# First splits and rotary table on VectorE, shorter tap tables, single constant products in new places, new step orders

## The diff under test

- `wqkvlo0` to `wqkvlo2` and `tables0` move from GpSimd's list to VectorE's; each split and each table gets a semaphore of its own, as do the three hidden tiles of the MLP.
- The power table has 64 instants instead of 128 (`DOUBLINGS` 6 instead of 7). The coefficients get a second set, multiplied by the 64th power, and each group of taps is made by two products, each for 64 rows.
- `warmup` issues one product instead of four, in 64 places instead of 12: 37 of them up to `qproj1`, the others between the steps of attention and MLP up to the end. It waits for the exponentials of the scores issued before it.
- VectorE starts the doublings ahead of the first statistics; its two pad fills move behind; GpSimd's fills are spread between its powers.
- All five lists of steps are in a new order.

```diff
-DOUBLINGS = 7
-WARM = 4
+DOUBLINGS = 6
+HALFSPAN = 1 << DOUBLINGS
...
 PE_ORDER = """
-warmup0 warmup1 warmup2 warmup3 warmup4 taps0 fwda0 tspec0 tspec1 warmup5 backa0 warmup6 fwdb0 warmup7 tin0 warmup8
-qproj0 kproj0 tin1 tbias0 kproj1 backb0 qproj1 warmup9 warmup10 fwda1 tq0 tk0 warmup11 score0 backa1 vproj0 tpe0 tpo0
...
-tq15 tpo14 score15 tpe14 valo14 vale14 mt6 tpo15 tout14 tpe15 valo15 vale15 wout14 tout15 wout15 upa6 upb6 upc6 down6
-mt7 upa7 upb7 upc7 down7
+warmup0 warmup1 warmup2 warmup3 warmup4 warmup5 warmup6 warmup7 warmup8 warmup9 warmup10 warmup11 warmup12 warmup13
+warmup14 warmup15 warmup16 taps0 warmup17 warmup18 tspec0 fwda0 tspec1 warmup19 backa0 warmup20 warmup21 warmup22
+warmup23 warmup24 warmup25 warmup26 warmup27 fwdb0 warmup28 warmup29 tin0 warmup30 warmup31 warmup32 qproj0 kproj0
+warmup33 warmup34 tin1 tbias0 warmup35 qproj1 fwda1 backb0 kproj1 tk0 warmup36 tq0 vproj0 score0 fwdb1 backa1 tpe0
+tpo0 tin2 vale0 valo0 vproj1 tk1 tin3 kproj2 tq1 warmup37 qproj2 score1 vproj2 backb1 tpo1 warmup38 tpe1 warmup39
+valo1 vale1 tout0 warmup40 warmup41 qproj3 kproj3 wout0 tk2 tq2 tout1 score2 wout1 vproj3 warmup42 tpo2 tin4 tpe2
...
+tpo15 vale15 valo15 wout14 tout15 warmup57 wout15 upc6 upa6 upb6 warmup58 warmup59 down6 warmup60 mt7 warmup61
+warmup62 warmup63 upa7 upb7 upc7 down7
 """
...
+            def odd_scores_free():
+                need(pe, odd_exp, issued["score"])
 
             def warmup(n):
                 if n == 0:
                     pe.wait_ge(init_done, 1)
-                for k in range(WARM):
-                    nc.tensor.matmul(p_s[0:2 * HEADS, 512:512 + 2 * P], minus_half[:, :],
-                                     minus_half[:, 0:1].broadcast_to([P, 2 * P]), start=True, stop=True)
+                odd_scores_free()
+                nc.tensor.matmul(p_s[0:2 * HEADS, 512:512 + 2 * P], minus_half[:, :],
+                                 minus_half[:, 0:1].broadcast_to([P, 2 * P]), start=True, stop=True)
 
             def taps(s):
                 t_low_free()
                 pe.wait_ge(grown, DOUBLINGS + 1)
-                pe.wait_ge(spread_done, 1)
+                pe.wait_ge(spread_done, 2)
                 pe.wait_ge(ident_in, 16 * 2)
                 for g in range(GROUPS):
-                    nc.tensor.matmul(p_t[:, g * TAPS * CHANNELS:(g + 1) * TAPS * CHANNELS], waves[:, g, :],
-                                     spread[:, g, :, :].rearrange("p a c -> p (a c)"), start=(g == 0), stop=True, skip_group_check=True)
...
+                    for u in range(2):
+                        nc.tensor.matmul(p_t[u * HALFSPAN:(u + 1) * HALFSPAN, g * TAPS * CHANNELS:(g + 1) * TAPS * CHANNELS],
+                                         waves[:, g, 0:HALFSPAN], spread[:, u, g, :, :].rearrange("p a c -> p (a c)"),
+                                         start=(g == 0), stop=True, skip_group_check=True)
...
 DVE_ORDER = """
-params0 ystat0 init0 grow0 grow1 grow2 grow3 grow4 grow5 grow6 factors0 ystat1 own0 cmula0 cadda0 nextspan0 cmulq0
-ystat2 conva0 zstat0 lo0 cmulb0 rotq0 rotk0 lo1 sumsq0 clamp0 ystat3 rotk1 biases0 rotq1 sumsq1 clamp1 convb0 cmula1
...
+params0 init0 grow0 grow1 grow2 grow3 grow4 grow5 factors0 scatter0 scatter1 ystat0 own0 init1 cmula0 cadda0 nextspan0
+init2 ystat1 conva0 zstat0 cmulq0 ystat2 wqkvlo0 wqkvlo1 cmulb0 lo0 tables0 ystat3 rotq0 sumsq0 clamp0 lo1 wqkvlo2
...
+        def low_part(eng, nc_eng, n):
+            l, part = n // 3, n % 3
+            eng.wait_ge(w_hi, l + 1)
+            cols = slice(part * INNER, (part + 1) * INNER)
+            nc_eng.tensor_tensor(wqkv[:, 1, l, cols], wqkv_in[:, cols], wqkv[:, 0, l, cols].bitcast(F32),
+                                 ALU.subtract).then_inc(w_lo[n], 1)
+
+        def table(eng, nc_eng, l):
+            eng.wait_ge(rope_in, 16 * 2)
+            if l == LAYERS - 1:
+                eng.wait_ge(tab_done[0], 1)
+            nc_eng.tensor_tensor(tab[:, l], rope, scl[:, l, :].unsqueeze(1).broadcast_to([P, BLKS, 4 * DH]),
+                                 ALU.mult).then_inc(tab_done[l], 1)
```

More of the change, by code:

```diff
@@ L62 @@
+shift_in6 shift_v4 shift_in7 mlp_in1 shift_v5 shift_in8 shift_in9 shift_v6 mlp_in2 shift_v7 shift_v8 shift_in10
+shift_in11 mlp_in3 shift_in12 shift_v9 shift_v10 shift_in13 mlp_in4 shift_v11 shift_v12 shift_in14 mlp_in5 shift_in15
+shift_v13 shift_v14 mlp_in6 shift_v15 store4 store5 mlp_in7 store6 store7
 """
 PE_ORDER = """
[L64 to L65 removed]
@@ new lines @@
+qproj6 score5 kproj6 down0 vproj6 tpo5 mt1 warmup47 tpe5 valo5 vale5 upc1 tout4 kproj7 qproj7 upb1 upa1 wout4 warmup48
+tq6 tk6 tout5 score6 wout5 vproj7 tin8 warmup49 tpo6 warmup50 tin9 tpe6 valo6 tk7 tq7 vale6 score7 mt2 qproj8 kproj8
+vproj8 tpe7 down1 tout6 warmup51 tpo7 upa2 vale7 valo7 upc2 upb2 qproj9 wout6 kproj9 tq8 tin10 tout7 tk8 score8 down2
+vproj9 tpe8 wout7 tpo8 vale8 valo8 tin11 tq9 tk9 kproj10 qproj10 score9 vproj10 mt3 warmup52 tpo9 warmup53 tpe9 tout8
+valo9 vale9 upa3 upb3 qproj11 kproj11 vproj11 wout8 tk10 tout9 tin12 tq10 upc3 score10 wout9 vproj12 tin13 tpo10
@@ new lines @@
+warmup54 tpe10 valo10 tk11 tq11 vale10 score11 kproj12 mt4 qproj12 tout10 down3 tpo11 tpe11 valo11 vale11 upa4 upb4
+qproj13 kproj13 wout10 tk12 tout11 tq12 warmup55 upc4 score12 wout11 tpe12 vproj13 tpo12 tin14 vale12 tk13 tq13 valo12
+score13 kproj14 qproj14 down4 tpo13 mt5 vproj14 tpe13 valo13 vale13 tin15 warmup56 upa5 qproj15 kproj15 upc5 tout12
+upb5 tout13 wout12 tq14 tk14 wout13 score14 down5 vproj15 tq15 tk15 tpe14 score15 tpo14 vale14 valo14 tpe15 mt6 tout14
+tpo15 vale15 valo15 wout14 tout15 warmup57 wout15 upc6 upa6 upb6 warmup58 warmup59 down6 warmup60 mt7 warmup61
@@ L90 @@
-expo15 expe15 mhi6 cpo15 cpe15 cout14 cout15 ga6 gb6 gc6 mhi7 ga7 gb7 gc7
+gates0 ctaps0 negown0 negnext0 wqkvhi0 hi0 wonehi0 sqq0 sqk0 hi1 sqq1 sqk1 ck0 cq0 cv0 expo0 expe0 cpe0 cpo0 hi2
+wqkvhi1 hi3 ck1 sqk2 cq1 cv1 sqq2 wonehi1 expo1 expe1 cpo1 cpe1 cv2 cout0 sqq3 sqk3 ck2 cq2 cout1 expo2 expe2 cpo2 hi4
+cpe2 cq3 ck3 cv3 sqk4 expo3 sqq4 expe3 mhi0 cpo3 cpe3 cv4 hi5 gb0 gc0 ga0 sqk5 sqq5 cout2 cq4 ck4 cout3 expo4 expe4
+cpo4 cpe4 hi6 ck5 cq5 hi7 sqq6 cv5 expo5 sqk6 expe5 mhi1 cpo5 cpe5 cv6 gc1 cout4 sqk7 sqq7 gb1 ga1 cq6 ck6 cout5 expo6
@@ new lines @@
+hi8 expe6 cpo6 cpe6 ck7 cq7 cv7 hi9 mhi2 expe7 sqk8 sqq8 cv8 expo7 cout6 cpe7 cpo7 gc2 gb2 ga2 sqq9 sqk9 cq8 hi10 ck8
+cout7 expe8 expo8 cv9 cpe8 cpo8 ck9 cq9 hi11 sqq10 sqk10 expo9 expe9 cv10 cpo9 cpe9 mhi3 cout8 ga3 gb3 sqq11 sqk11
+cv11 ck10 cout9 cq10 hi12 gc3 expo10 expe10 cpo10 cv12 cpe10 hi13 ck11 cq11 mhi4 sqk12 sqq12 expo11 expe11 cpo11 cpe11
+cout10 ga4 gb4 sqq13 sqk13 ck12 cq12 cout11 gc4 expe12 expo12 cpe12 cpo12 hi14 cv13 ck13 cq13 sqk14 expo13 sqq14
+expe13 mhi5 cpo13 cpe13 cv14 hi15 ga5 sqq15 sqk15 gc5 cout12 gb5 cout13 cq14 ck14 expe14 expo14 cq15 ck15 cpe14 cv15
@@ new lines @@
+sumsq6 clamp6 recip5 norm5 hidc1 sumsq7 hidb1 clamp7 adda4 hida1 rotq7 rotk7 maxo6 adda5 maxe6 lo8 mstat2 recip6 norm6
+lo9 maxe7 mlo2 maxo7 sumsq8 clamp8 rotq8 rotk8 madd1 recip7 norm7 hidc2 hidb2 hida2 adda6 rotq9 sumsq9 clamp9 lo10
+maxe8 maxo8 madd2 rotk9 adda7 recip8 norm8 wonelo1 mstat3 lo11 maxo9 maxe9 rotk10 rotq10 sumsq10 clamp10 mlo3 recip9
+norm9 hida3 hidb3 rotq11 adda8 rotk11 sumsq11 clamp11 lo12 maxo10 maxe10 adda9 hidc3 mstat4 recip10 norm10 lo13 maxe11
+maxo11 mlo4 rotk12 sumsq12 clamp12 rotq12 madd3 recip11 norm11 hida4 hidb4 rotq13 sumsq13 clamp13 adda10 rotk13 maxe12
@@ L116 @@
-sck14 addk15 rnorm15 addq15 sck15 scq15 rest5 mrstd6 rest6 mnorm6 mrstd7 mnorm7 rest7
+init0 pads0 power1 power2 power3 power4 power5 power6 pads1 power7 power8 pads2 yrs0 pads3 ynorm0 yrs1 ynorm1 zrs0
+znorm0 yrs2 ynorm2 carried0 caddb0 yrs3 addq0 rnorm0 addk0 sck0 scq0 addq1 ynorm3 zrs1 znorm1 rnorm1 addk1 sck1 scq1
+carried1 caddb1 addk2 zrs2 rnorm2 addq2 sck2 scq2 znorm2 addq3 rnorm3 scq3 addk3 sck3 mrstd0 mnorm0 zrs3 znorm3 addk4
+rnorm4 addq4 scq4 sck4 addk5 rnorm5 sck5 addq5 scq5 wqkvlo3 wqkvlo4 mrstd1 wqkvlo5 mnorm1 addq6 addk6 rnorm6 scq6 sck6
@@ L117 @@
+rnorm7 addq7 addk7 sck7 scq7 mrstd2 mnorm2 tables1 rnorm8 addq8 addk8 scq8 sck8 addq9 rnorm9 scq9 addk9 sck9 mrstd3
+mnorm3 addk10 addq10 rnorm10 sck10 scq10 addq11 addk11 rnorm11 sck11 scq11 mrstd4 mnorm4 rest4 addk12 rnorm12 addq12
+sck12 scq12 addq13 rnorm13 addk13 sck13 scq13 mrstd5 mnorm5 rest5 addk14 addq14 rnorm14 sck14 scq14 addq15 rnorm15
+addk15 scq15 sck15 mrstd6 mnorm6 rest6 rest7 mrstd7 mnorm7
 """
@@ L250, in build_program @@
         first_back, second_back, first_added, second_added = (sem(n) for n in ("first_back", "second_back", "first_added", "second_added"))
-        w_hi, w_lo, tab_done = sem("w_hi"), sem("w_lo"), sem("tab_done")
+        w_hi = sem("w_hi")
+        w_lo = [sem(f"w_lo{n}") for n in range(3 * LAYERS)]
+        tab_done = [sem(f"tab_done{l}") for l in range(LAYERS)]
         w1_hi, w1_lo, lb_mm, b1_done = (sem(n) for n in ("w1_hi", "w1_lo", "lb_mm", "b1_done"))
@@ L269, in build_program @@
```

(92 more changed lines are left out.)

84 lines of the change are left out of this document (26 added, 58 removed).

## What the kernel has to compute

```python
def _L0_attn_ref(x, delta, alpha, beta, gamma, omega):      # x: (16, 512, 128)
    p, a = sigmoid(delta), sigmoid(alpha)
    q = 1.0 - p * a
    kernel = p * beta * exp(t * log(q))                     # t = 0 .. 511, 16 states a channel
    k = einsum('dnl,dn->dl', kernel, gamma * scale)
    return causal convolution of x with k (by FFT) + x * omega
def _layer(x, wqkv, qs, ksc, wo, lg, lb, w1, b1, w2, b2):   # twice, DIM 128, 8 heads of 64
    q, k, v = split(shift_token(x) @ wqkv, 3)
    q, k = rotary_xpos(l2norm(q) * qs, l2norm(k) * ksc)
    x = x + local_attention(q, k, v) @ wo                   # windows of 64, with the window before
    h = layernorm(shift_token(x)) * lg + lb
    a, g = split(h @ w1 + b1, 2)
    return x + (a * gelu(g)) @ w2 + b2
x = x + _L0_attn_ref(layernorm(x), ...)
x = x + _L0_ffn_ref(layernorm(x), ...)                      # both layers
```

## Where the time went without the edit

| | |
|---|---|
| time, median of 3 | 255.58 us (255.37 to 256.22) |
| span of the profiled execution, slowest core | 253.1 us (cores 249.1 to 253.1) |
| TensorE matmul busy | 228.4 us, 90% |
| GpSimd busy | 172.8 us, 68% |
| VectorE busy | 155.3 us, 61% |
| ScalarE busy | 146.4 us, 58% |
| chain that ended last | TensorE 57%, GpSimd 12%, issue 9%, ScalarE 7%, VectorE 7%, DMA 4% |
| mean granted clock, cores 0 to 7 | 0.948 to 0.968 |

### One profiled run, no edit

One profiled execution on the slowest core, in us unless ns is written; L12 is line 12 of the kernel. 1 busy time (PEld: TensorE's weight loads), 2 busy tenths in 40 slices (PEclk: granted clock), 3 DMA queues, 4 the chain that ended last, 5 costly groups with the idle time before them and its releaser, 6 DMA issues.

```text
span 253.1 us, 6610 instructions; the slowest of 8 cores (249.1 to 253.1 us)
## 1 busy us (share of the span) xinstructions
PE 228.4 (90%) x2266; PEld 181.7 (72%) x2266; DVE 155.3 (61%) x372; ACT 146.4 (58%) x330; POOL 172.8 (68%) x168
## 2 busy tenths in 40 slices
PE   8999989999899988999989999699899999898574
PEld 3399547767777767787868888487678688777564
DVE  1702827469485787948857882985479497652421
ACT  2021005117275758888787885879496868586220
POOL 1809386989969999956992994699369859960210
PEclk9977998599999999999999999999999999999955
DMA  4996300000121021003101120202001020040000
GB/s 116 233 262 169 126 10 3 0 1 5 30 51 42 12 55 29 0 13 76 26 10 45 27 50 14 53 3 51 4 3 31 19 63 1 13 108 0 15 19 21
DMA packets 13705, 11.42 MB, mean 45 GB/s; under 512 B 6845, under 2 KB 10858, under 8 KB 13674
## 3 DMA queue, kind: packets, MB, share of 16 engines
q1 hardware_dynamic: 13674, 11.00, 17.8%
HBM read 5.70 MB, written 0.52 MB: 25 GB/s over the span
## 4 chain that ended last, share of the span: by engine, by line
PE 57%; POOL 12%; issue 9%; ACT 7%; DVE 7%; DMA 4%; SPq 2%; POOLq 0%; DVEq 0%; ACTq 0%
PE p_qk L375 6%; PE p_qk L588 6%; PE p_v L375 5%; PE p_s L419 5%; POOL rn L1186 5%; PE p_small L616 4%; PE p_s L563 4%; PE p_t L375 4%; PE p_small L659 3%; ACT pS L751 3%; PE p_v L607 2%; POOL qk L1169 2%; PE p_t L579 2%; PE p_t L572 2%; PE p_t L538 2%
## 5 line engine op out<-in xcount | busy, mean ns | idle before, releaser
L1186 POOL TENSOR_TENSOR rn<-ss,minus_half 128x16 f32<-128x16 f32 x16 | 46.6, 2911 | 8.8 <-DVE ss L989 7.8
L751 ACT ACTIVATE pS<-p_s,nmax 128x128 f32<-128x128 f32 x128 | 35.8, 387 | 8.1 <-DVE nmax L993 7.7
L1169 POOL TENSOR_TENSOR qk<-t,rn 128x512 f32<-128x512 f32 x32 | 32.8, 1044 | 1.2 <-POOL rn L1186 1.0
L375 PE MATMUL p_qk<-wqkv,hT 128*128 128x512 f32 x96 | 29.0, 425 | 2.6 <-issue 2.1
L959 DVE TENSOR_TENSOR t<-p_qk,tab 128x512 f32<-128x512 f32 x32 | 21.9, 686 | 10.4 <-ACT sq L713 6.0
L1159 POOL TENSOR_TENSOR t<-t 128x512 f32<-128x512 f32 x16 | 20.5, 1280 | 8.0 <-DVE t L963 8.0
L993 DVE TENSOR_REDUCE nmax<-p_s 128x4 f32<-128x512 f32 x32 | 21.0, 685 | 7.0 <-PE p_s L563 6.9
L419 PE MATMUL p_s<-minus_half 128*16 128x256 f32 x96 | 24.1, 405 | 0.9 <-POOL minus_half L1090 0.9
L1164 POOL TENSOR_TENSOR t<-t 128x512 f32<-128x512 f32 x16 | 20.4, 1278 | 4.2 <-DVE t L963 4.1
L1190 POOL TENSOR_TENSOR mrs<-mrs,minus_half 128x2 f32<-128x2 f32 x8 | 5.6, 705 | 25.3 <-DVE mnm L1044 25.1
L375 PEld LDWEIGHTS p_qk<-wqkv,hT 128*128 128x128 f32 x96 | 17.1, 197 | 7.1 <-issue 4.2
(11 more groups left out here) (116 smaller groups left out, 524.3 us busy)
## 6 DMA issues: line engine op xcount, KB each, us to landing
Vs<-V SPq DMA_DIRECT2D x28, 130.0 KB, 2.4
wqkv_in<-in_wqkv_dram SPq DMA_DIRECT2D x2, 768.0 KB, 7.9
w_in<-in_w_dram SPq DMA_DIRECT2D x2, 341.0 KB, 8.6
x<-in_x_dram SPq DMA_DIRECT2D x4, 128.0 KB, 11.4
wave<-in_wave_dram SPq DMA_DIRECT2D x1, 512.0 KB, 4.4
back<-in_back_dram SPq DMA_DIRECT2D x1, 512.0 KB, 5.7
tab<-in_rope_dram SPq DMA_DIRECT2D x1, 512.0 KB, 12.9
wo<-in_wo_dram SPq DMA_DIRECT2D x1, 512.0 KB, 10.8
```

Source lines behind the costliest of these rows:

```text
L375: last = nc.tensor.matmul(out, weights(a), moving(b), start=(k == 0), stop=(k == 2))
L751: last = nc.scalar.activation(pS[:, m % 2, j, :], p_s[:, j * P:(j + 1) * P], ACT.Exp, bias=nmax[:, m % 2, j:j + 1])
L1169: return nc.gpsimd.tensor_tensor(qk[:, m % 2, cols].rearrange("p (h d) -> p h d", d=DH), t1[:, m % 2, cols].rearrange("p (h d) -> p h d", ...
L1186: nc.gpsimd.tensor_tensor(rn[:, m % 2, :], ss[:, m % 2, :], minus_half[:, :], ALU.pow).then_inc(rn_done, 1)
```

## A guess before measuring

Serial chains were taken to bound beginning and end (the end at low clock), TensorE largely the middle. Terms -1.8 + 1.7 - 2 + 3.5 - 1 - 2.5 = -2.1 gave 253.5 us, range 248.5 to 258 us.

## Timing with the edit

Run time went down by 4.6%.

The change took the kernel from 255.9 us to 243.06 us (median of 4 runs, 242.76 to 243.83; 255.37 to 256.37 for the runs of before beside it). The ratio is 0.9542, 95% interval 0.948 to 0.9603.

What follows compares the result with a forecast made beforehand.

Steps and rivals of the forecast that it cites:

- The taps can start 1.8 us sooner: Beginning: without the last doubling and with statistics no longer first on VectorE, taps start near 10.6 instead of 12.39 us, -1.8.
- 64 half-wide passes at 95 ns each, 6.1 us, so 1.7 us more: Beginning, tap products: 64 passes with half the stationary columns replace 32 passes taking 4.36 us, +1.7 us.
- Fewer constant products and work off GpSimd, -2 us: Beginning: fewer constant products on the chain, and splits and rotary table taken off GpSimd, busy 6.55 of 8 us, give -2.
- Twenty constant products in the middle, +3.5 us: Middle: twenty new products at 0.46 us, 9.2 us in all, buy no clock; TensorE idle time takes in some, +3.5.
- The dip at 42 to 50 us gives a third of its 3.4 us back: Clock dip to 0.57 at 42 to 50 us loses 3.4 us; perhaps a third returns, -1 us.
- -2.5 us at the end: End: last products, 7.1 us, 3.6 us shorter at high clock; constant products add 0.4; clock may still fall, so -2.5.

## Review

### Why the prediction was too small

The kernel became 12.8 us faster by the runs beside each other (255.9 to 243.06 us). The prediction said faster, 253.5 us with a range of 248.5 to 258, and missed by 10 us. Nearly all of the miss lies ahead of the first score: the prediction's terms there add up to -3.1 us, and on the slowest core it came 12.2 us sooner (57.8 to 45.6 us).

**The main cause: a front in which TensorE no longer waits or runs slowly.** It has two parts, each shown by runs.

- **The short tap table, about 5 us.** Alone in the old kernel it gave 5.1 us (ratio 0.9799); put back long in the new one, the time rose by 4.9 us (0.9736 against 0.9542). Two cores of the latter run had no more low clock than with the short table, and they took about 3 us more; the rest stands beside more low clock on the slowest core.
- **The new order, with the splits and the table off GpSimd, the remaining 7 us or so.** These work only together. With the short table in the old order and the work on GpSimd the ratio was 0.9799. The new order alone, with the work put back on GpSimd, gave nothing more: 0.984 (250.32 us, 7.6 us more than after). The work moved to VectorE in the old order, with the short table, gave nothing either (undisturbed cores 247.8 us in the median, against 245.4 without the move): GpSimd then waited 6.02 us for VectorE's statistics and began its next step 0.4 us sooner. Both together gave 0.9542. A further piece of the order is VectorE's wait for the second pair's load: put back ahead of the spectra it cost nothing on cores whose load came by 17.5 us and 5 to 6 us on those whose load came later, and the slowest core sets the time.

The parts do not add up: put back one at a time, the long table, the work on GpSimd and the wait for the load cost 4.9, 7.6 and 4.7 us, 17.2 in all, where the whole change gave 12.8. Each is the price with the other parts in place.

Step by step, as the prediction put it:

- **"The taps can start 1.8 us sooner": right in kind.** They started at 11.29 instead of 12.39 us, 1.1 us.
- **"64 half-wide passes at 95 ns each, 6.1 us, so 1.7 us more": wrong, and the step that failed first.** They took 2.06 us, 32 ns each, against 4.36 us for 32 whole ones: 2.3 us less and not 1.7 more, so the term was off by 4.0 us. The estimate gave a half-wide pass nearly the price of a whole one. Successive passes here write different halves of the output rows. The Trainium skill, in "TensorEngine Tiling (Array Packing)", Key Properties, says that different tiles of the array can load weights and multiply in parallel; the trace fits that, with a pass every 32 ns while one weight load takes 138 ns (whole ones: every 117 ns at a clock of 1.00, a load 192 ns). How much is due to the alternation and how much to the half width was not separated.
- **The dip of the clock behind the taps: not in the sum at all.** Before, the clock was 0.83 from 14 to 16 us and 0.50 from 16 to 22 us, from inside the long tap block onwards, an estimated 3.4 us of lost clock ((1 - 0.83) x 2 + 0.50 x 6), and the prediction priced only the dip at 42 to 50 us. With the short block the clock stayed at 1.00 there on all eight cores, in the old order and in the new. With the long one put back in the new order it fell to 0.50 again on four of the eight, and on the slowest core the first sixteen spectrum passes took 3.78 instead of 2.05 us.
- **"Fewer constant products and work off GpSimd, -2 us": the work off GpSimd was mis-sized, the constant products showed no gain.** With the table and splits back on GpSimd in the new order the kernel took 7.6 us more. The GpSimd part was judged by its share of busy time; what counted was what stood behind it in its list. The normalization that feeds the first tile started at 31.00 instead of 25.14 us, and the first tile came 5.05 us late. Leaving out twenty more constant products of the front, in the new order, changed nothing that can be measured (244.14 us, ratio 0.9591, interval overlapping): the clock fell to 0.53 from 24 to 36 us on the slowest core, but the first score came at the same time. What the step from 48 to 37 of them ahead of the first score gave was not measured by itself.
- **"Twenty constant products in the middle, +3.5 us": right in kind, too large.** Without them and the last seven, the stretch from the first to the last block's scores took 1.5 us less in the mean over six cores, of their 9.2 us. The rest fell into time in which TensorE waited.
- **"The dip at 42 to 50 us gives a third of its 3.4 us back": it moved.** After, it lies at about 37.6 to 41.0 us on the slowest core (clock 0.72 from 36 to 42 us, (1 - 0.72) x 6 = 1.7 us lost), so half of it came back.
- **"-2.5 us at the end": right on the slowest core, where the end took 2.5 us less.** In the mean over the cores it is 1.5 us. Without the last seven constant products the clock falls to 0.50 there, and the end takes 28.3 to 30.1 instead of 26.7 to 26.9 us; on a core where it stayed low the last product group took 2.91 instead of 1.59 us. The added products earn 2.3 us in the mean.

The even balance of the middle and the end is also shown: without all 27 of their constant products the kernel took 243.35 and 243.6 us in its undisturbed runs, practically the time of the change.

**What stays open.** How the 7 us of the new order split over its single steps was not settled. In the kernel before with the short table, the second pair's statistics were moved together with the table and splits on GpSimd, and only two cores were undisturbed; one of them, late without the move, took 3 to 4 us less in the mean. Nor was another place for the splits on GpSimd tried in the new order, behind the normalization; the 7.6 us hold for the old place. Why the clock fell behind the long block on four cores of the new order and on all eight of the old one is open as well: an idle gap of 0.20 to 1.11 us stood ahead of the block on just those four, but on some cores of the kernel before the clock fell without such a gap.

### What to carry to other kernels

Ask of each in-order engine what stands behind a piece of work in its list, not how busy the engine is: 6.1 us of splits and table on an engine that is idle for long stretches cost 7.6 us of the kernel, because one small normalization queued behind them and the clock fell in the wait, and a wait for a load in front of unrelated work cost 5 to 6 us on whichever core got its load late. The same wait had cost nothing while a slower block ahead of it hid it. Price a removed slow block with the low clock that follows it, and look at the spread of the cores, since the slowest sets the time. Two causes that work only together need a run for each corner: the same move was worth 7.6 us in one order and nothing in the other.

### What the runs showed of the hardware

- **A busy TensorE can lose its clock.** Before, it was busy without a gap from 14 to 16 us (0.60 us idle ahead of 12.39 us), in the tap block of 32 passes with 32 columns each, and the clock fell there to 0.83 and then 0.50; it fell on all eight cores, on some with no gap ahead of the block. In the run with the long table put back it was the same on core 0 (0.66, then 0.50, at 2.00 us busy of 2.00), but on four cores without a gap ahead of the block it stayed at 1.00. With the same sums in passes of 32 ns it stayed at 1.00 on every core, also behind gaps of 0.50 and 0.52 us.
- **Half-wide passes that alternate between the halves of the output rows ran at 32 ns each, whole ones at 117 ns, both at a clock of 1.00.** Twice as many products took little more than half the time (2.06 against 3.76 us).
- **GpSimd is held up by VectorE.** The normalization of two tiles took 2.35 us instead of 0.88 while VectorE ran its last split and multiplied a table of 1024 columns. The Trainium skill, in "SBUF — State Buffer", SBUF: two separate sides, has the two engines share one pair of ports as an exclusive lock, which a VectorE operation with two inputs in SBUF takes for its whole length; the trace agrees: 1.7 us of such work of VectorE lie inside the stretched instruction, which took 1.5 us longer.
- **One load lands at very different times on the eight cores.** VectorE's statistics, which wait for the second pair's load, began at 15.0 us on one core and at 19.8 us on another in one execution.
